# Taking 46 matmuls with unread products out of TensorE's waits between stages

## The chip, the cores and the metric

The kernel runs on the 8 cores of one Trainium2 chip. Each core has a TensorE (PE in the profile, with its weight loads shown as PEld), a VectorE (DVE), a ScalarE (ACT), a GpSimd (POOL) and a queue engine (SP) that issues transfers. The metric is the device time of one execution in microseconds, taken on the slowest of the 8 cores. No data passes between cores: each computes its own half of one sequence from beginning to end.

## The reference, cut to what matters

Four layers, each followed by a residual add and a LayerNorm, on x of shape (4, 512, 1024) in float32:

```
x = LN(x + x @ (weight * block_mask).T)
x = LN(x + (silu(x @ Wg.T) * (x @ Wu.T)) @ Wd.T)      # Wg, Wu, Wd from 4-bit codes and scales, 2752 wide
x = LN(x + attention(x; wq, wk, wv, wo))               # 32 heads of 32, rotary, causal
x = LN(x + x @ W.T + b + sum_e softmax_e(q.k) * (x @ A_e.T) @ B_e.T)
```

## The kernel before, in words

Two cores share a sequence: both compute all 512 tokens of the first two layers and all keys, and each takes 256 tokens ("own") of the queries and of what follows. A float32 product is made from two rounded parts of each operand (HI and LO) in three passes, so every product is three matmuls, each with a weight load of 128 columns.

The work stands in four blocks of instructions, one after the other: `first_layer` (layers one and two), `project_qkv`, `attention` and `output_and_lora`. In each block every engine has its own list of instructions, written out by hand, with semaphores between the engines. At the end of a block all engines meet: none begins its next list until all have come to the end of theirs. In the profile such a start is put down to "PEq" with the line of the block before.

The ends and beginnings of the blocks, where the change is:

- `first_layer` ends with the LayerNorm of the second layer. TensorE turns the last two columns of products (`turn(KT - 2)`, `turn(KT - 1)`, L710), VectorE adds them to x and computes the statistics (L92 to L115), ScalarE and VectorE normalize (L121, L127), TensorE transposes the four tiles of x into PSUM, 32 transposes in four groups (L790), and ScalarE (L510) and VectorE (L637) split each group into `xT`. The function `keep_busy(n)` (L773 to L776) issues n matmuls of 128x128 by 128x512 into `gate_up`, whose contents nobody reads afterwards; it is called with 24 between the turns and the transposes, and with 6 after the transposes.
- `project_qkv` takes 12 units of weight: queries and keys in turn (L1074; 48 matmuls of 256 columns for a unit of queries, 48 of 512 for a unit of keys), then four units of values (L1087). `rotate` on VectorE (L1015 to L1021) and `split_hi`, `split_lo` (L959, L1004) prepare the unit after next once a unit's products are there. After the last unit TensorE waits until the last but one is taken from PSUM, and issues 5 matmuls of 128x512 into the bank set that this frees (L1095 to L1097). ScalarE (L972) and VectorE (L1032) copy the last unit meanwhile.
- `attention` computes scores, exponentials and outputs per head. At its end TensorE issues 11 matmuls of 96x512 into `ps_k` (L1266 to L1268), while VectorE and ScalarE normalize and split the last two groups of outputs (L1192 to L1200, L1168).
- `output_and_lora` begins with 96 matmuls of 128x512 for the output projection of two tiles (L1518), with eight transposes between them (L1472), and goes on with the residual add (L1401), the LayerNorm and the fourth layer.

Of the kernel before, what the change touches and what calls it, by code (L numbers as in the profile page):

```python
# [24 lines left out]
P = 128  # L25
# [12 lines left out]
HEADS, HD = 32, 32  # L38
J = HD // 2
QK_GROUPS = 4  # L40
# [5 lines left out]
PART_ROWS, LOAD_STEPS = 3 * HD, 3 * 2 * 16  # L46
# [7 lines left out]
HI, LO = 0, 1  # L54
# [3 lines left out]
def flat(ap):  # L58
    return ap.rearrange("p a n -> p (a n)")
# [229 lines left out]
def first_layer(nc, x_in, weight, mask, codes, scales, other_mask, next_weight, x, xT, stage, wide, ident, ident_b, above_b, other_b):  # L289
# [12 lines left out]

    silu_at = {(max(2 * c + 3, 5 + c), 2): c for c in range(CH)}
    product_of = {u + 1: c for (u, _), c in silu_at.items()}
    last_unit = lambda j: UP_UNITS + (CH * j + CH - 1) // KT
    take_of = {last_unit(j) + 4: j for j in range(KT)}
    TURNED_EARLY = 6

    with ExitStack() as ctx:
# [4 lines left out]
        ps = ctx.enter_context(nc.psum_tensor("l0_ps", [P, TILES, D], F32))  # L314
# [7 lines left out]
        inter = sb("inter", [P, 2, CH, SEQ], F32R)  # L322
# [7 lines left out]
        gate_up = ps[:, FFN_PAIR, :].rearrange("p (m t) -> p m t", t=BANK)  # L330
# [41 lines left out]
        with nc.Block() as block:  # L372
# [290 lines left out]
            def _(pe):  # L663
# [40 lines left out]
                def turn(j):  # L704
                    pe.wait_ge(y_taken, j + 1)
                    if j >= TURNED_EARLY:

                        pe.wait_ge(added, j - TURNED_EARLY + 1)
                    for t in range(TILES):
                        m = nc.tensor.transpose(bank(j)[:, t, :], yT[:, j, t * P:(t + 1) * P], ident[:])  # L710
                    m.then_inc(y_turned, 1)
# [24 lines left out]
                half = lambda n: slice(n * SEQ // HALVES, (n + 1) * SEQ // HALVES)  # L736
# [14 lines left out]
                for u in range(UP_UNITS, UNITS):  # L751
                    pe.wait_ge(weights.w_lo, u + 1)
                    for k in range(KT):
# [9 lines left out]
                        for wa, wb in PASSES:  # L763
                            mm = nc.tensor.matmul(gate_up[:, (j + 1) % 2, :], w_unit(u, wa, k),  # L764
                                                  inter[:, wb, c, :], start=(c == 0 and (wa, wb) == PASSES[0]),
                                                  stop=(c == CH - 1 and (wa, wb) == PASSES[-1]))
                    mm.then_inc(unit_done, 1)
                    if u == UNITS - 3:

                        pe.wait_ge(weights.scaled, UNITS)  # L770
                        for j in range(TURNED_EARLY):
                            turn(j)
                def keep_busy(n):  # L773

                    for _ in range(n):
                        nc.tensor.matmul(gate_up[:, 0, :], inter[:, HI, 0, 0:P], inter[:, HI, 0, :], start=True, stop=True)  # L776

                turn(KT - 2)
                turn(KT - 1)
                keep_busy(24)  # L780
                for n, t in turns:
                    if t >= 2:
                        pe.wait_ge(ln.x_ready_v, t - 1)
# [5 lines left out]
                    for kt in range(KT):  # L789
                        m = nc.tensor.transpose(turned_tile(n)[:, kt, :], x[:, t, kt * P:(kt + 1) * P], ident[:])  # L790
                    m.then_inc(x2_turned, 1)
                keep_busy(6)
                pe.wait_ge(constants, 1)


# [95 lines left out]
def project_qkv(nc, xT, stage, wide, o_rows, weight, q_tables, k_tables, q_out, k_out, v_sb, q_sb, k_sb, maxima):  # L891
# [10 lines left out]
    with ExitStack() as ctx:  # L902
# [7 lines left out]
        ps = ctx.enter_context(nc.psum_tensor("qkv_ps", [P, 2, 2, BANK], F32))  # L910
# [4 lines left out]
        v_taken = [sem(f"v_taken{h}") for h in range(2)]  # L915
# [10 lines left out]
        def heads_at(u, t):  # L926
            h = (u - QK_UNITS) * TILES + t - (V_STEPS - AHEAD + 1)
            return range(max(h, 0), h + 1 if h < AHEAD - 2 else AHEAD)


        with nc.Block() as block:
# [124 lines left out]
            @block.tensor  # L1056
            def _(pe):
                own = lambda ap: ap.rearrange("p (a o t) -> p a o t", o=2, t=P)[:, :, 0, :]
                for u in range(UNITS):
                    s = u % 2  # L1060
                    if 2 <= u < QK_UNITS + 2:

                        pe.wait_ge(rotated, 6 * (u - 1))
                    elif u >= QK_UNITS + 2:
                        for bank in range(2):
                            pe.wait_ge(v_taken[bank], u - QK_UNITS - 1)
                    if u < QK_UNITS:
                        for kt in range(KT):
                            if u >= 2 and kt % (KT // 2) == 0:
                                pe.wait_ge(w_lo, 2 * (u - 2) + 1 + kt // (KT // 2))  # L1070
                            for ab in range(2):
                                for wa, wb in PASSES:
                                    tok = xT[:, wb, kt, :]
                                    mm = nc.tensor.matmul(ps[:, s, ab, 0:tokens(u)], w[:, s, wa, kt, ab, :],  # L1074
                                                          tok if of_keys(u) else own(tok),
                                                          start=(kt == 0 and (wa, wb) == PASSES[0]),
                                                          stop=(kt == KT - 1 and (wa, wb) == PASSES[-1]))
                    else:
                        pe.wait_ge(w_lo, 2 * (u - 2) + 2)
                        for t in range(TILES):  # L1080
                            for h in heads_at(u, t):
                                maxima.scores(pe, h)
                                if h == GROUP - 1:
                                    maxima.turn(pe, 0)
                            for kt in range(KT):
                                for wa, wb in PASSES:
                                    mm = nc.tensor.matmul(ps[:, s, t // 2, t % 2 * 2 * P:(t % 2 + 1) * 2 * P],  # L1087
                                                          xT[:, wa, kt, t * P:(t + 1) * P],
                                                          w[:, s, wb, kt].rearrange("p a i -> p (a i)"),
                                                          start=(kt == 0 and (wa, wb) == PASSES[0]),  # L1090
                                                          stop=(kt == KT - 1 and (wa, wb) == PASSES[-1]))
                    mm.then_inc(y_ready, 1)

                for half in range(2):
                    pe.wait_ge(v_taken[half], QK_GROUPS - 1)  # L1095
                for _ in range(5):
                    nc.tensor.matmul(ps[:, 0, 0, :], xT[:, HI, 0, 0:P], xT[:, HI, 0, :], start=True, stop=True)  # L1097


def attention(nc, maxima, q_in, k_in, q, k, v_sb, o_w, stage, o_wt, oT, next_weight):  # L1100

# [10 lines left out]
    with ExitStack() as ctx:  # L1112
# [7 lines left out]
        ps_k = ctx.enter_context(nc.psum_tensor("at_ps_k", [P, 2, TILES, OWN], F32))  # L1120
# [7 lines left out]
        with nc.Block() as block:  # L1128
# [91 lines left out]
            @block.tensor  # L1220
            def _(pe):
                def second_scores(i):
                    g, hh = i // GROUP, i % GROUP
                    if hh == 0:
                        pe.wait_ge(maxima.placed[g % 2], (g // 2 + 1) * 32)
                    if i >= 2:
                        pe.wait_ge(exp_ready, i - 1)
                    q_i, k_i = maxima.head(i, PART_ROWS + 1)
                    for t in range(TILES):
                        out = ps_k[:, i % 2, t, :]  # L1230
                        nc.tensor.matmul(out, k_i[:, t * P:(t + 1) * P], q_i, start=True, stop=True)
                        n = t // 2
                        m = maxima.mask(out[:, n * P:(n + 1) * P], t % 2, True)
                    m.then_inc(k_ready, 1)

                def outputs(f, t):

                    if t == 0:
                        pe.wait_ge(exp_ready, (f + 1) * FOUR)
                        if f >= 2:  # L1240
                            pe.wait_ge(o_ready, f - 1)
                    at, n = (t * OWN, OWN) if t < 2 else (2 * OWN + (t - 2) * P, P)
                    for which in range(2):
                        for j in range(FOUR):
                            i = f * FOUR + j
                            weights = ones[:] if which else v_sb[:, t, i * HD:(i + 1) * HD]

                            m = nc.tensor.matmul(ps_o[j * HD:(j + 1) * HD, f % 2, which, OWN - n:OWN], weights,
                                                 prob[:, i % PROBS, at:at + n], start=(t == which == 0),
                                                 stop=(t == TILES - 1), skip_group_check=True, tile_position=(0, j * HD))  # L1250
                    if t == TILES - 1:
                        m.then_inc(group_out, 1)

                pe.wait_ge(filled, 1)
                for i in range(HEADS):
                    second_scores(i)
                    if i + AHEAD < HEADS:
                        maxima.scores(pe, i + AHEAD)
                    if (i + AHEAD) % GROUP == GROUP - 1 and i + AHEAD < HEADS:
                        maxima.turn(pe, (i + AHEAD) // GROUP)  # L1260
                    if i >= FOUR:
                        outputs(i // FOUR - 1, i % FOUR)
                for t in range(TILES):
                    outputs(HEADS // FOUR - 1, t)

                q_i, k_i = maxima.head(HEADS - 1, PART_ROWS)  # L1266
                for _ in range(11):
                    nc.tensor.matmul(flat(ps_k[:, 0, 0:2, :]), k_i[:, 0:P], k_i, start=True, stop=True)  # L1268


def output_and_lora(nc, oT, o_wt, x, stage, wide, qhk_w, lin_w, bias, lora_b, ident, out):
# [394 lines left out]
```

## Time and profile before

| | |
|---|---|
| median of 3 runs | 784.67 us (782.27 to 791.69) |
| the profiled execution | 781.42 us |
| its span on the slowest core (core 5) | 779.6 us, so 1.8 us lie around the span |
| spans of the other seven cores | 768.5 to 775.7 us |
| TensorE matmul busy, core 5 | 708.8 us, 91% of the span |
| VectorE, ScalarE, GpSimd busy | 72%, 59%, 36% |

The profile is of one execution, and the time of the program is that of the core that ends last. TensorE's clock has two levels, 1.2 and 2.4 GHz; the profile gives the granted clock of a stretch as a share of the full one, so 0.50 is the lower level. A busy TensorE is not one that runs at its full clock.

### The profile page before, as it was taken

How to read it: one execution, taken by the hardware profiler on the slowest of the kernel's cores; microseconds unless marked ns; L12 is line 12 of the kernel's file. 1: busy time of each engine (PE TensorE's matmuls, PEld its weight loads, DVE VectorE, ACT ScalarE, POOL GpSimd, SP SyncE). 2: the span in 40 equal slices, each digit the busy share in tenths (PEclk: the TensorE clock that was granted, in tenths of full speed). 3: DMA queues.
4: the chain of work that ended last, by engine and by line, in shares of the span. 5: the costliest groups of instructions: out<-in, count | busy, mean ns of one | idle time of the engine just before them, and what ended most of it. 6: DMA issues, size and time to landing. Idle time of an engine off the chain costs nothing. (4 is left out here: it accounts for less than half of the span.)

```text
span 779.6 us, 10465 instructions; the slowest of 8 cores (768.5 to 779.6 us)
## 1 busy us (share of the span) xinstructions
PE 708.8 (91%) x4028; PEld 585.9 (75%) x4028; DVE 562.7 (72%) x697; ACT 462.7 (59%) x565; POOL 280.1 (36%) x189
## 2 busy tenths in 40 slices
PE   3897479999999999999999987998999999999985
PEld 2676468888888888887888766977998766667874
DVE  2459685999999999999988856577633366655656
ACT  4376385999999998999998623233320344443421
POOL 0003235877788777877656511300000000000110
PEclk9799699999999999999999998999999999999998
DMA  9935034676776766667776530679990255116301
GB/s 273 297 107 163 0 96 121 175 203 187 192 196 188 204 190 195 191 186 194 207 193 177 120 108 1 230 202 285 255 224 13 96 136 153 36 53 203 116 21 54
DMA packets 40753, 121.63 MB, mean 156 GB/s; under 512 B 5216, under 2 KB 10752, under 8 KB 39168
## 3 DMA queue, kind: packets, MB, share of 16 engines
q1 hardware_dynamic: 36288, 114.64, 52.6%
q10 hardware_dynamic: 4416, 6.33, 2.5%
q8 instruction: 32, 0.52, 0.3%
q14 instruction: 17, 0.14, 0.1%
HBM read 113.57 MB, written 7.34 MB: 155 GB/s over the span
## 5 line engine op out<-in xcount | busy, mean ns | idle before, releaser
L697 PE MATMUL l_ps<-xT,nf_w 128*128 128x512 f32 (+1 forms) x1080 | 238.9, 384 | 7.7 <-ACT l_act_g L449 2.8
L697 PEld LDWEIGHTS l_ps<-xT,nf_w 128*128 128x128 f32 x1080 | 198.8, 191 | 47.6 <-issue 6.3
L285 POOL TENSOR_TENSOR nf_w<-stage,nf_w 128x1024 fp32r<-128x1024 f32 x65 | 156.3, 2405 | 5.2
L283 POOL CAST nf_w<-stage 128x1024 fp32r<-128x1024 f32 x65 | 67.6, 1040 | 178.8 <-DVE stage L276 174.6
L764 PE MATMUL l_ps<-l_inter,nf_w 128*128 128x512 f32 x528 | 120.7, 390 | 0.4 <-POOL nf_w L285 0.4
L255 ACT ACTIVATE l_ps<-nf_code 128x1024 f32<-128x1024 int32 x122 | 119.6, 1014 | 1.5 <-DVE stage L259 1.4
L764 PEld LDWEIGHTS l_ps<-l_inter,nf_w 128*128 128x128 f32 x528 | 98.9, 188 | 21.7 <-POOL nf_w L285 1.3
L264 DVE SCALAR_TENSOR_TENSOR l_ps<-nf_below,l_ps 128x1024 f32<-128x1024 f32 x61 | 74.8, 1226 | 27.1 <-ACT l_ps L255 27.0
L1346 POOL TENSOR_TENSOR x<-x,lora_bias 128x1024 f32<-128x1024 f32 x2 | 5.7, 2862 | 243.7 <-PE lora_ps_y L1472 243.7
L270 DVE SCALAR_TENSOR_TENSOR l_ps<-stage,l_ps 128x1024 f32<-128x1024 f32 x61 | 75.0, 1229 | 6.7 <-DVE l_ps L264 0.5
L255 ACT ACTIVATE stage<-nf_code 128x1024 f32<-128x1024 int32 x65 | 68.4, 1053 | 13.6 <-DMA nf_code<-in_codes 13.4
L276 DVE TENSOR_TENSOR stage<-l_ps,nf_scale 128x1024 f32<-128x1024 f32 x61 | 74.7, 1224 | 2.1
L259 DVE SCALAR_TENSOR_TENSOR stage<-stage,l_ps 128x1024 f32<-128x1024 f32 x61 | 73.8, 1210 | 0.6 <-ACT l_ps L255 0.6
L1074 PE MATMUL qkv_ps<-xT,wide 128*128 128x512 f32 (+1 forms) x384 | 67.6, 337 | 5.1 <-DVE wide L1004 3.7
L1074 PEld LDWEIGHTS qkv_ps<-xT,wide 128*128 128x128 f32 x384 | 59.2, 190 | 13.5 <-issue 6.0
L255 ACT ACTIVATE nf_below<-nf_code 128x1024 f32<-128x1024 int32 x65 | 68.2, 1050 | 0.0
L867 DVE TENSOR_REDUCE max_top<-max_ps 128x1 f32<-128x256 f32 x64 | 34.5, 555 | 40.5 <-PE max_ps L836 40.5
L255 ACT ACTIVATE l_ps<-l_ps 128x1024 f32<-128x1024 f32 x61 | 61.7, 1012 | 0.0
L678 PE MATMUL l_ps<-l_w,xT 128*128 128x512 f32 x192 | 50.5, 426 | 8.1 <-DVE l_w L536 8.1
L678 PEld LDWEIGHTS l_ps<-l_w,xT 128*128 128x128 f32 x192 | 39.7, 209 | 17.9 <-issue 9.1
L1087 PE MATMUL qkv_ps<-wide,xT 128*128 128x256 f32 x384 | 49.8, 290 | 0.0
L1087 PEld LDWEIGHTS qkv_ps<-wide,xT 128*128 128x128 f32 x384 | 48.2, 197 | 0.1
(177 smaller groups left out, 908.1 us busy)
## 6 DMA issues: line engine op xcount, KB each, us to landing
nf_code<-in_codes SPq DMA_DIRECT2D x65, 512.0 KB, 5.0
nf_scale<-in_scales SPq DMA_DIRECT2D x130, 256.0 KB, 4.2
stage<-in_qkv_w SPq DMA_DIRECT2D x12, 1024.0 KB, 9.4
k<-between_k SPq DMA_DIRECT2D x24, 256.0 KB, 7.6
l_m_raw<-in_attn_mask SPq DMA_DIRECT2D x8, 512.0 KB, 11.8
l_w_raw<-in_attn_w SPq DMA_DIRECT2D x8, 512.0 KB, 9.1
between_k<-o_rows ACTq DMA_DIRECT2D x16, 256.0 KB
stage<-in_o_w SPq DMA_DIRECT2D x8, 512.0 KB, 7.2
```

The costliest lines, as they stand in the source:

```text
L255: a.activation(out, x, ACT.Prelu, bias=bias, scale=scale, alpha=alpha).then_inc(self.ramp_ready, 1)
L259: self.nc.vector.scalar_tensor_tensor(self.value(u), self.value(u), OUTER, self.first(u), ALU.max, ALU.add).then_inc(self.above_ready, 1)
L264: self.nc.vector.scalar_tensor_tensor(self.third(u), self.low(u), LOWER, self.third(u), ALU.min, ALU.add).then_inc(self.below_ready, 1)
L270: self.nc.vector.scalar_tensor_tensor(self.third(u), self.value(u), UPPER, self.third(u), ALU.max, ALU.add).then_inc(self.value_ready, 1)
L276: self.nc.vector.tensor_tensor(self.value(u), self.third(u), self.scale[:, u % 2, :], ALU.mult).then_inc(self.scaled, 1)
L283: self.nc.gpsimd.tensor_copy(slot[:, HI, :], self.value(u)).then_inc(self.w_hi, 1)
L285: self.nc.gpsimd.tensor_tensor(slot[:, LO, :], self.value(u), slot[:, HI, :].bitcast(F32), ALU.subtract).then_inc(self.w_lo, 1)
L678: mm = nc.tensor.matmul(ps[:, t, h * BANK:(h + 1) * BANK], xT[:, wa, kt, t * P:(t + 1) * P], w[:, wb, kt, h * BANK:(h + 1) * BANK], start= ...
L697: mm = nc.tensor.matmul(gate_up[:, m, tokens], w_unit(u, wa, kt), xT[:, wb, kt, tokens], start=(kt == 0 and (wa, wb) == PASSES[0]), stop=( ...
L764: mm = nc.tensor.matmul(gate_up[:, (j + 1) % 2, :], w_unit(u, wa, k), inter[:, wb, c, :], start=(c == 0 and (wa, wb) == PASSES[0]), stop=( ...
L1074: mm = nc.tensor.matmul(ps[:, s, ab, 0:tokens(u)], w[:, s, wa, kt, ab, :], tok if of_keys(u) else own(tok), start=(kt == 0 and (wa, wb) == ...
L1087: mm = nc.tensor.matmul(ps[:, s, t // 2, t % 2 * 2 * P:(t % 2 + 1) * 2 * P], xT[:, wa, kt, t * P:(t + 1) * P], w[:, s, wb, kt].rearrange(" ...
```

## The change

The function `keep_busy` and its two calls, the 5 matmuls at the end of `project_qkv` with the two waits ahead of them, and the 11 matmuls at the end of `attention` are deleted. Nothing is put in their place, and no other instruction is moved.

```
                 turn(KT - 2)
                 turn(KT - 1)
-                keep_busy(24)
                 for n, t in turns:
...
                     m.then_inc(x2_turned, 1)
-                keep_busy(6)
                 pe.wait_ge(constants, 1)
...
                     mm.then_inc(y_ready, 1)
 
-                for half in range(2):
-                    pe.wait_ge(v_taken[half], QK_GROUPS - 1)
-                for _ in range(5):
-                    nc.tensor.matmul(ps[:, 0, 0, :], xT[:, HI, 0, 0:P], xT[:, HI, 0, :], start=True, stop=True)
...
                 for t in range(TILES):
                     outputs(HEADS // FOUR - 1, t)
 
-                q_i, k_i = maxima.head(HEADS - 1, PART_ROWS)
-                for _ in range(11):
-                    nc.tensor.matmul(flat(ps_k[:, 0, 0:2, :]), k_i[:, 0:P], k_i, start=True, stop=True)
```

## Rows read from the trace of the kernel before

**Rows 1.** Spans and mean granted clock of two cores.
```profile
core 0: 775.7 us, clock 0.973
core 5: 779.6 us, clock 0.969
```

**Rows 2.** Removed matmuls by line, core 5: ns min/median/max, first and last start.
```profile
L776 PE MATMUL l_ps<-l_inter x30: 388/389/481, 466.4 to 483.3; 128*128 128x512 f32 x30
...
L1097 PE MATMUL qkv_ps<-xT x5: 389/396/398, 615.0 to 615.9; 128*128 128x512 f32 x5
...
L1268 PE MATMUL at_ps_k<-k x11: 388/389/500, 698.9 to 701.3; 96*128 96x512 f32 x11
```

**Rows 3.** Timeline of TensorE, core 5, second LayerNorm: start, length, instructions, idle before.
```profile
466.42 5.69 PE L776 MATMUL l_ps<-l_inter 128*128 128x512 f32 x24
475.90 6.38 PE L790 MATMUL l_ps<-ident,x 128*128 128x128 f32 x32 [3.78 <-DVE x L127]
482.03 1.64 PE L776 MATMUL l_ps<-l_inter 128*128 128x512 f32 x6
```

**Rows 4.** The same timeline, core 1, with the first query matmuls.
```profile
471.01 2.84 PE L790 MATMUL l_ps<-ident,x 128*128 128x128 f32 x24 [1.83 <-DVE x L127]
474.82 1.07 PE L790 MATMUL l_ps<-ident,x 128*128 128x128 f32 x8 [0.96 <-DVE xT L637]
...
478.52 7.82 PE L1074 MATMUL qkv_ps<-xT,wide 128*128 128x256 f32 x56 [1.24 <-PEq L372]
```

**Rows 5.** The same timeline, core 0.
```profile
474.52 5.38 PE L790 MATMUL l_ps<-ident,x 128*128 128x128 f32 x32 [3.08 <-DVE x L127]
...
482.79 3.46 PE L1074 MATMUL qkv_ps<-xT,wide 128*128 128x256 f32 x27 [1.49 <-PEq L372]
```

**Rows 6.** Busy time by stretch, core 5; PEclk (third number from the end) is the granted clock.
```profile
474.59:481.42 6.83, 5.52 (x26) 5.53 (x27) 3.86 (x6) 4.50 (x5) 0.00 (x0) 0.50 0.00 0
```

**Rows 7.** The same view, core 0.
```profile
474.93:478.35 3.42, 3.42 (x19) 3.42 (x18) 1.39 (x2) 2.57 (x3) 0.00 (x0) 0.50 0.00 0
```

**Rows 8.** The same view, core 1.
```profile
472.00:479.40 7.40, 5.19 (x38) 4.40 (x37) 5.20 (x5) 4.25 (x5) 0.92 (x1) 1.00 0.01 2
```

**Rows 9.** Timeline of TensorE, core 5, the first units of queries and keys.
```profile
485.04 22.63 PE L1074 MATMUL qkv_ps<-xT,wide 128*128 128x256 f32 x144 [1.37 <-PEq L372]
508.90 11.37 PE L1074 MATMUL qkv_ps<-xT,wide 128*128 128x512 f32 x50 [1.23 <-DVE wide L1004]
```

**Rows 10.** Timeline of TensorE, core 0, a unit of values in which the clock fell.
```profile
583.14 0.38 PE L851 MATMUL max_ps<-k,q 96*128 96x256 f32 x1 [1.75 <-DVE max_top L867]
...
584.20 4.60 PE L1087 MATMUL qkv_ps<-wide,xT 128*128 128x256 f32 x24
```

**Rows 11.** Timeline of all engines, core 5, from the last values to attention.
```profile
612.03 3.11 PE L1087 MATMUL qkv_ps<-wide,xT 128*128 128x256 f32 x24
...
614.98 1.33 PE L1097 MATMUL qkv_ps<-xT 128*128 128x512 f32 x5
615.18 0.59 ACT L972 COPY v<-qkv_ps 128x512 f32<-128x512 f32 x1 [7.49 <-PE qkv_ps L1087]
615.18 0.69 DVE L1032 COPY v<-qkv_ps 128x512 f32<-128x512 f32 x1 [2.23 <-PE qkv_ps L1087]
...
616.57 1.28 ACT L1162 ACT_TABLE_LOAD   x1 [0.80 <-PEq L931]
```

**Rows 12.** Timeline of all engines, core 5, the end of attention.
```profile
698.91 2.79 PE L1268 MATMUL at_ps_k<-k 96*128 96x512 f32 x11
...
702.23 0.42 DVE L1200 TENSOR_TENSOR o_rows<-at_o,o_rows 128x256 fp32r<-128x256 f32 x1 [0.47 <-ACT o_rows L1168]
```

**Rows 13.** The chain of work that ended last, core 5, in order of time: start, length, what.
```profile
702.97 19.33 PE lora_ps_y L1518 x84
...
723.17 2.77 PE lora_ps_y L1518 x12
...
725.97 1.24 DVE x L1401
```

More of the change, by code:

```diff
@@ L772, in _ @@
                             turn(j)
-                def keep_busy(n):
-                    for _ in range(n):
-                        nc.tensor.matmul(gate_up[:, 0, :], inter[:, HI, 0, 0:P], inter[:, HI, 0, :], start=True, stop=True)
                 turn(KT - 2)
                 turn(KT - 1)
-                keep_busy(24)
                 for n, t in turns:
@@ L791, in _ @@
                     m.then_inc(x2_turned, 1)
-                keep_busy(6)
                 pe.wait_ge(constants, 1)
@@ L1092, in _ @@
                     mm.then_inc(y_ready, 1)
[L1094 to L1097, printed above, removed]
 def attention(nc, maxima, q_in, k_in, q, k, v_sb, o_w, stage, o_wt, oT, next_weight):
@@ L1264, in _ @@
                     outputs(HEADS // FOUR - 1, t)
-                q_i, k_i = maxima.head(HEADS - 1, PART_ROWS)
-                for _ in range(11):
-                    nc.tensor.matmul(flat(ps_k[:, 0, 0:2, :]), k_i[:, 0:P], k_i, start=True, stop=True)
 def output_and_lora(nc, oT, o_wt, x, stage, wide, qhk_w, lin_w, bias, lora_b, ident, out):
```

## The prediction

> **What bounds the kernel now.** I read the cores first, then the removed lines, then TensorE's timeline around each of them, the granted clock of those stretches, and the chain of waits last. The time is that of core 5 in the profiled execution, 779.6 us of span, with core 0 next at 775.7 us [rows 1]. None of the removed matmuls releases anything by its product; what they can do is to hold TensorE's own list up, to keep the meeting of the engines at the end of a block waiting, and to change the clock at which the next work runs. There are three places, with 24 + 6, 5 and 11 matmuls [rows 2].
>
> At the first place TensorE has nothing to do while VectorE and ScalarE finish the LayerNorm: the 24 end at 472.1 us, the transposes begin at 475.90 us after 3.78 us of waiting for VectorE's normalized tile [rows 3]. At the second and third the other engines empty PSUM and split the last outputs. At each place the next block is bound by TensorE: it issues the first three units of `project_qkv` as one run of 144 matmuls without a wait, 22.63 us [rows 9], and the chain that ends last passes through the 96 matmuls of the output projection from 702.97 us to 725.94 us, and only then goes to VectorE's residual add at 725.97 us [rows 13]. A TensorE that starts these blocks at half clock delays everything behind it by what it loses.
>
> **What the removed matmuls hold up now.** The sum is made on core 5 of the profiled execution (781.42 us with the 1.8 us around the span).
>
> The 24: from 466.42 us to 472.11 us, while the transposes wait for VectorE until 475.90 us. On core 1, where they end closest to the transposes, 1.83 us are still idle [rows 4]. Taking them out gains nothing by itself.
>
> The 6: on core 5 they end at 483.67 us and the first query matmul starts at 485.04 us [rows 3, 9], 1.37 us later, behind the splits of ScalarE and VectorE. Nothing gained here either; the splits are the cover.
>
> The 5: they end at 616.31 us, ScalarE's copy at 615.77 us, VectorE's at 615.87 us, and all three engines begin `attention` from 616.57 us on [rows 11]. Here TensorE comes last to the meeting, by 616.31 - 615.87 = 0.44 us. Without the five, VectorE is last. The gain is between 0 and 0.44 us; I take 0.4, since nothing else is late by the rows, and it stays to the end because `attention` begins with TensorE's scores.
>
> The 11: they end at 701.70 us, VectorE's last subtraction at 702.65 us [rows 12]. No gain; VectorE covers them by 0.95 us.
>
> **What the clock will do.** The rows show a clock that falls after or in waits and comes back only after a stretch of work. On core 5 it fell at 474.59 us, 2.5 us after the 24 had ended, and was 0.50 until 481.42 us, 6.83 us [rows 6]. On core 0 it was 0.50 from 474.93 us to 478.35 us, 3.42 us [rows 7]. On core 1 it did not fall at all [rows 8]. In a unit of values on core 0, 1.75 us of waiting with short work behind them was enough: the next 24 matmuls took 4.60 us [rows 10], where the same 24 take 3.11 us at full clock [rows 11]. So one short fall costs 4.60 - 3.11 = 1.5 us, close to half of the 3.42 us of rows 7, and I price a fall at half of its length: 1.7 us for the short one of rows 7 and 3.4 us for the long one of rows 6. These are the bounds; a fall that begins in the idle time before the work costs only half of what is left when the work begins, as on core 5, where 481.42 - 475.90 = 5.52 us were left, 2.8 us.
>
> First place, the transposes. From their first to the first query matmul it is 478.52 - 471.01 = 7.51 us at full clock on core 1 [rows 4], 482.79 - 474.52 = 8.27 us with the short fall on core 0 [rows 5, 7], and 485.04 - 475.90 = 9.14 us with the long one on core 5 [rows 3, 6, 9]. Without the 24, TensorE is idle from 466.7 us to 475.90 us; every core should begin its transposes at half clock. The price is 0.8 to 1.6 us against a core that had none, and 0 to 0.9 us against a core that had the short fall; core 5 pays the most already. Bounds for the core that ends last: 0 and 1.6. I take 0.3: nothing for core 5, and 0 to 0.9 for core 0, which would end close behind or ahead of it.
>
> There is a rule that bears on when the clock comes back here. On core 5 it rose at 481.42 us [rows 6], and from 475.90 us until then TensorE had done nothing but transposes [rows 3]; on core 0 the same holds for the rise at 478.35 us [rows 5, 7]. The Trainium skill, TensorE: Matmul & The Clock Gate, section "Part 4: PE-mode transpose", says that transposes don't bring the full clock, since they are not counted as matmuls are. By that rule all 32 transposes would stay slow, and the price here would be the 1.6 us of the upper bound rather than 0.3. The trace differs for these float32 transposes, and I go by the trace.
>
> First place, the start of `project_qkv`. Without the 6, TensorE is idle from the last transpose to the first query matmul: 485.04 - 482.28 = 2.76 us on core 5 [rows 3, 9], 482.79 - 479.90 = 2.89 us on core 0 [rows 5], 478.52 - 475.89 = 2.63 us on core 1 [rows 4]. That is longer than the 1.75 us of rows 10, and it follows transposes that ran partly at half clock, so I expect the clock to be down at the start of the queries on most cores. What hides it? Nothing: the 144 matmuls run without a wait [rows 9], and VectorE's preparation of the next unit counts from TensorE's end of a unit, so the 1.23 us of waiting at 508.90 us move along with it. Bounds 0 and 3.4; between the short fall (1.7) and what core 5's long one had left (2.8) I take 2.2.
>
> Second place. Without the 5, TensorE is idle from 615.14 us to about 616.4 us, 1.2 us, with scores ahead and dense matmuls behind it. This is shorter than any wait that lowered the clock in these rows. I take 0; the upper bound is one short fall, 1.7 us.
>
> Third place. Without the 11, TensorE is idle from 698.9 us to 702.97 us, 4.1 us [rows 12, 13]. On core 5 an idle stretch of 3.78 us saw the clock fall [rows 3, 6]. I expect the fall on every core. The output projection then starts at half clock or drops to it within its first matmuls. Bounds 1.7 and 3.4 where it falls; I take 2.0, in the lower half, since no core in these rows had more than 5.52 us at half clock behind the start of its work (2.8) and core 0 had 3.8 (1.9). VectorE's and ScalarE's weight splits run beside it, but the add at 725.97 us waits for the last product [rows 13], and what follows counts from there.
>
> **The sum.** 0.3 + 2.2 - 0.4 + 0 + 2.0 = +4.1 us on the core that ends last: 781.4 becomes 785.5 us in a profiled execution like this one, and the median of 784.67 us becomes 788.8 us, 0.5% more. The profiled execution lies 3.25 us below the median; I carry the difference over, not the ratio. About 2% (16 us) is what a measurement of this kernel can tell from no change; its three runs lay 9 us apart, so the median of after can miss by 2 or 3 us.
>
> **The rivals.**
>
> Other side, not slower (0.10): the clock doesn't fall in these waits, or a fall is no dearer than the one that is paid now, and only the earlier meeting at 616 us is left. The deciding point is the 4.1 us before the output projection: if the clock is still full at 703 us there, this case holds. Its time is 784.7 - 0.4 = 784.3 us. For it speaks core 1, which kept its clock through 1.83 us of idleness and 2.6 us partly filled by the 6; against it, core 5's fall in 3.78 us.
>
> Only the long gap counts (0.13): the clock stays up in the 2.8 us ahead of the queries, and falls in the 4.1 us ahead of the output projection. Then 2.2 falls out: 0.3 - 0.4 + 2.0 = +1.9 us, 786.6 us. Against it speak rows 10, where 1.75 us of waiting did it. The Trainium skill's page TensorE: Matmul & The Clock Gate, section "Why this matters for your kernels", gives this rule: only idle gaps of some length between bursts of matmuls bring the clock down, and by its figure the gap ahead of the queries would be harmless and the last one not.
>
> Every fall is long, and `attention` begins with one too (0.14): 1.6 + 3.4 - 0.4 + 1.7 + 3.4 = +9.7 us, 794.4 us. For it speaks that the end is the worst of 8 cores, each with falls of its own length; against it, that the core with the dearest fall would have to be the one that is last already.
>
> The change makes no difference because something else meets the start of the queries, such as a table or weight that lands late: then 2.2 is hidden, which is the time of the second rival. The 22.63 us without a wait [rows 9] speak against it; I give it none of its own.
>
> **Chances and range.** Forecast 0.60, the rivals 0.10, 0.13 and 0.14, and 0.03 for something not seen. The range takes in the forecast, the second and the third rival, and cuts off the first and the scatter below it: 784.5 to 795 us. Slower by over 2% would be above 800.4 us: 0.02. Faster by over 2% has no mechanism: 0.01. Within 2%: 0.97.
>
> **What would show it.** The granted clock at 0.50 in the first 3 to 7 us of the queries and of the output projection, on most cores, and for the first 3 to 7 us of the transposes on all. The transposes' first to the first query 8.3 to 9.1 us on every core. The first 144 matmuls of `project_qkv` 24.3 us or more in place of 22.63. The start of `attention` about 0.7 us after the end of VectorE's copy. The 96 matmuls of the output projection with their transposes 24.7 us or more in place of 22.97. I would be wrong if the clock held at the last place, if the falls moved into places where VectorE hides them, or if falls elsewhere (the first 125 us, the values) came out otherwise in the runs, by more than these few microseconds.

## The result, and the profile after

The changed kernel takes 803.78 us (median of 4 runs, 801.92 to 806.8), the kernel before 787.11 us over its 4 runs (782.27 to 791.69). The ratio is 1.0205, with a 95% interval of 1.0113 to 1.0297: slower by 16 us (9 to 23 us by the interval), where the prediction had 4 us and a range that ended at 795 us. Ratios here and below leave out executions in which the cores of a die ran disturbed, and since such cores have spans and mean clocks (0.93 to 0.94) like those of the cores that the change slows, an execution or two with the effect may have been left out with them.

The cores tell where to look. This is the view of the cores of the changed kernel (span, mean granted clock):

```profile
core 0: 780.8 us, clock 0.962
core 1: 800.9 us, clock 0.937
core 2: 776.8 us, clock 0.973
core 3: 782.4 us, clock 0.966
core 4: 792.5 us, clock 0.941
core 5: 782.5 us, clock 0.966
core 6: 778.4 us, clock 0.961
core 7: 803.8 us, clock 0.940
```

Five cores lie between 776.8 and 782.5 us, each 3 to 10 us above the same core of before (768.5 to 779.6 us). Three lie 19 to 32 us above it, at a mean clock of about 0.94. The next view is busy time by stretch of core 7; the columns are PE, PEld, DVE, ACT, POOL, then the granted clock, the DMA share and GB/s:

```profile
623.28:625.00 1.72, 1.72 (x14) 1.38 (x15) 0.18 (x1) 1.56 (x2) 0.00 (x0) 1.00 0.40 98
625.00:665.98 40.98, 40.20 (x230) 25.64 (x229) 15.33 (x24) 10.77 (x24) 0.00 (x0) 0.50 0.37 106
665.98:670.00 4.02, 4.02 (x48) 2.97 (x50) 1.83 (x4) 2.50 (x5) 0.00 (x0) 1.00 0.00 0
```

The same view of core 4 and of core 1:

```profile
613.10:654.10 41.00, 40.22 (x229) 25.58 (x227) 15.21 (x24) 10.66 (x24) 0.00 (x0) 0.50 0.37 103
```
```profile
622.10:663.10 41.00, 40.22 (x230) 25.65 (x229) 15.39 (x24) 10.82 (x24) 0.00 (x0) 0.50 0.40 110
```

On all three cores the clock falls to 1.2 GHz 1.7 to 1.9 us after the first score of the attention and stays there for 41 us, with a TensorE that is busy for 40.2 of them: a PE row full of nines is no sign of a full clock. What it does in that time is seen in the count: 230 matmuls in 41 us, where core 5 of the kernel before did 397 in its first 41 us of attention (clock 0.96 there):

```profile
616.78:657.76 40.98, 39.21 (x397) 27.03 (x397) 24.14 (x39) 19.23 (x39) 0.00 (x0) 0.96 0.64 178
```

What it costs is read from the first and the last start of the score matmuls, of core 7 and then of core 2 of the changed kernel:

```profile
L1219 PE MATMUL at_ps_k<-q,k x128: 362/364/583, 623.3 to 717.8; 97*128 97x256 f32 x128
```
```profile
L1219 PE MATMUL at_ps_k<-q,k x128: 362/364/385, 614.4 to 690.8; 97*128 97x256 f32 x128
```

94.5 us against 76.4 us: 18.1 us of one core, somewhat under half of the 41. In the kernel before, this stretch took 76.4 us on core 7 (612.73 to 689.17 us). Core 7's span grew by 30 us in all; of the other 12 us, 4.5 had arisen ahead of the transposes (473.73 to 478.18 us), where the change does nothing, 5.1 came between the first query and the first score, with falls of the clock at 549.9 and 590.9 us in places that the change doesn't touch, and 2.4 at the two other places. So some 10 of the 30 us of this one core, the slowest of one execution, arose in places that the change doesn't touch.

How the long stretch begins. The timeline of all engines on core 7, the answer to [rows 11]:

```profile
622.09 0.59 ACT L965 COPY v<-qkv_ps 128x512 f32<-128x512 f32 x1 [7.48 <-PE qkv_ps L1080]
622.09 0.69 DVE L1025 COPY v<-qkv_ps 128x512 f32<-128x512 f32 x1 [2.23 <-PE qkv_ps L1080]
...
623.07 1.28 ACT L1150 ACT_TABLE_LOAD   x1 [0.39 <-PEq L924]
...
623.28 0.38 PE L1219 MATMUL at_ps_k<-q,k 97*128 97x256 f32 x1 [1.22 <-DVE at_ones L1176]
```

The meeting of the engines is now 0.29 us after VectorE's copy (623.07 - 622.78) instead of 0.70: the predicted gain is there. TensorE is idle for 1.22 us, as predicted. And the clock falls 1.7 us into the scores.

The other two places, as the timeline of core 2 and the chain of core 7 show them (the answers to [rows 5, 9] and [rows 13]):

```profile
473.84 5.98 PE L784 MATMUL l_ps<-ident,x 128*128 128x128 f32 x32 [7.92 <-DVE x L127]
482.72 25.30 PE L1067 MATMUL qkv_ps<-xT,wide 128*128 128x256 f32 x144 [2.90 <-PEq L372]
```
```profile
726.04 20.92 PE lora_ps_y L1502 x84
...
747.84 2.76 PE lora_ps_y L1502 x12
...
750.62 1.24 DVE x L1385
```

The transposes start at half clock, and from their start to the first query it is 8.88 us on core 2 and 8.55 to 9.15 us over all eight cores. The 144 matmuls take 25.3 us on cores 1 and 2, 24.1 on core 0 and 23.9 on core 4 in place of 22.63, and 22.64 or 22.65 on the other four: the clock was down at the queries on cores 0, 1, 2 and 4 and up on the rest. The output projection takes 24.5 us on core 7 and up to 25.3 on the others in place of 23.0, and the clock was down at or soon after its start on all eight cores.

### The profile page after: what moved, and what is told of

It is laid out like the page before. It is cut to its first block and busy times, and to the rows that moved or that the text cites. A ratio compares the mean times of both kernels' runs of the same rounds, so it can differ in the third digit from the quotient of the medians.

```text
span 803.8 us, 10372 instructions; the slowest of 8 cores (776.8 to 803.8 us)
## 1 busy us (share of the span) xinstructions
PE 719.0 (89%) x3982; PEld 589.3 (73%) x3982; DVE 563.1 (70%) x697; ACT 462.5 (58%) x565; POOL 280.0 (35%) x189
```

## The experiments

**One place at a time.** Four kernels, each with a part of the change. Without the 5 alone:

```
-                for half in range(2):
-                    pe.wait_ge(v_taken[half], QK_GROUPS - 1)
-                for _ in range(5):
-                    nc.tensor.matmul(ps[:, 0, 0, :], xT[:, HI, 0, 0:P], xT[:, HI, 0, :], start=True, stop=True)
```

> Only the 5 matmuls between the values and the attention are gone; the 24, 6 and 11 stay. Theory A (the 1.2 us wait ahead of the attention lowers the clock there, and the attention's short matmuls don't bring it back for some 41 us): on some cores the granted clock is 0.50 for 41 us from shortly after the attention's start, such a core's span is 17 to 20 us longer, and since the slowest of eight cores counts, the median is 12 to 20 us above before. Theory B (the loss is the sum of ordinary falls at all three places): at most 2 us above before, no half-clock stretch longer than 7 us in the attention.

It had three cores with a long stretch of half clock from the attention's start: cores 6 and 7 for 41.0 us, core 3 for 13.7 us. Core 7, busy time by stretch:

```profile
606.50:608.20 1.70, 1.70 (x14) 1.36 (x15) 0.17 (x1) 1.53 (x2) 0.00 (x0) 1.00 0.52 140
608.20:649.20 41.00, 40.22 (x230) 25.65 (x229) 15.35 (x24) 10.78 (x24) 0.00 (x0) 0.50 0.36 104
```

Only one of its six executions can be compared, at 792.32 us, against 778.9, 779.35 and 782.96 us of the kernel before in the same session: some 12 us, a figure that rests on one execution. The kernel is measured once more below. Theory A holds on the stretches already; theory B allowed none over 7 us.

The reverse, the 5 kept and the rest gone:

```
-                keep_busy(24)
...
-                keep_busy(6)
...
-                for _ in range(11):
-                    nc.tensor.matmul(flat(ps_k[:, 0, 0:2, :]), k_i[:, 0:P], k_i, start=True, stop=True)
```

> The 24, the 6 and the 11 are gone, the 5 stay. Theory A: no core has the long half-clock stretch in the attention; what is left is what the prediction had summed for the other two places, 0.3 + 2.2 + 2.0, so 3 to 7 us above before. Theory B: nearly all of the loss stays, 12 us or more above before.

Ratio 1.0048 (0.9978 to 1.0117), 3.8 us, at most 9 by the interval. No core fell at the attention's start. Core 3, for one, kept its full clock through it:

```profile
618.00:692.00 74.00, 70.76 (x791) 48.75 (x794) 45.87 (x69) 36.07 (x75) 0.00 (x0) 1.00 0.42 120
```

With 5 of the 46 put back three quarters of the loss are gone by the middle values; that the long stretches are gone is seen in the traces and doesn't hang on the interval. Then the other two places by themselves; first the two calls of `keep_busy` deleted:

```
-                keep_busy(24)
...
-                keep_busy(6)
```

> Only the 24 and the 6 at the second LayerNorm are gone. Theory A: 1 to 4 us above before, with half-clock stretches in the transposes on all cores and at the start of the queries on most. Theory B: 6 us or more.

Ratio 1.0022 (0.9954 to 1.009), 1.7 us, half clock on all eight cores in the transposes and on six at the queries. Then the 11:

```
-                for _ in range(11):
-                    nc.tensor.matmul(flat(ps_k[:, 0, 0:2, :]), k_i[:, 0:P], k_i, start=True, stop=True)
```

> Only the 11 ahead of the output projection are gone. Theory A: 1.7 to 2.4 us above before, half clock for 3.4 to 5 us at the start of the output projection on every core. Theory B: 4 us or more.

Ratio 1.0017 (0.9967 to 1.0068), 1.3 us, half clock on all eight cores about the start of the output projection, for 3.4 us on six and 6.8 us on two. Each of these intervals holds 1, so the sizes are known only to within several microseconds, and the 1.3 us lie below the 1.7 to 2.4 that theory A had. Both places together are the kernel with the 5 kept, 3.8 us and no more than 9.

**Can dense work end the long stretch?** The 5 are gone, and 16 matmuls of 128x512 stand ahead of the third head:

```
                 for i in range(HEADS):
+                    if i == 2:
+                        for _ in range(16):
+                            nc.tensor.matmul(flat(ps_o[:, 1]), oT[:, LO, 0, 0:P], flat(oT[:, LO, 0:2, :]), start=True, stop=True)
                     second_scores(i)
```

> The 5 are gone as in the kernel without them, and 16 matmuls of 128x512 whose products nobody reads stand in the attention ahead of its third head. Theory A1 (the long half-clock stretch is one the attention's short matmuls can't leave, and dense ones can): no half-clock stretch in the attention is longer than some 10 us on any core, and none of the 41 us kind; the 16 cost 3.7 us at full clock and 7 us at half, so undisturbed cores end 3 to 8 us later than before, not 16 to 20. Theory A2 (once fallen there, the clock stays down for a fixed 41 us whatever runs): some core still has 41 us at 0.50, and such cores are 20 us or more later than before.

Three of eight cores fell again, 1.6 to 1.9 us after the first score, and all three were back after 6.8 us. Core 5, its stretches and then TensorE's timeline:

```profile
619.20:620.99 1.79, 1.78 (x15) 1.44 (x15) 0.24 (x1) 1.63 (x3) 0.00 (x0) 0.99 0.52 156
620.99:627.82 6.83, 6.83 (x26) 5.28 (x24) 1.99 (x4) 1.20 (x4) 0.00 (x0) 0.50 0.69 270
```
```profile
624.00 0.31 PE L836 MATMUL max_ps<-other_b,ident_b 128*128 128x128 bf16 x1
624.07 5.65 PE L1254 MATMUL at_ps_o<-o_rows 128*128 128x512 f32 x16
629.56 0.28 PE L1227 MATMUL at_ps_k<-q,k 97*128 97x256 f32 x1
```

The clock rose at 627.82 us, in the middle of the 16, and stayed up when the scores went on; on the other two cores it rose within the 16 as well. The ratio to before is 1.0047 (0.9997 to 1.0096): 3.7 us, which is the price of the 16 themselves (80.1 us from first to last score on the cores that didn't fall, in place of 76.4). A1 holds, A2 falls: the low clock isn't held for a fixed time. A clock that falls here stays down with the attention's first work behind it, scores of 97 and 96 rows with masks of 128x128 in bf16 between, and comes back with dense matmuls.

**Where must the dense matmuls stand?** The 5 moved behind the meeting of the engines:

```
+                for _ in range(5):
+                    nc.tensor.matmul(flat(ps_o[:, 1]), oT[:, LO, 0, 0:P], flat(oT[:, LO, 0:2, :]), start=True, stop=True)
                 pe.wait_ge(filled, 1)
```

> The 5 are moved behind the meeting of the engines: TensorE is idle for 1.2 us, then issues 5 matmuls of 128x512, then the scores. Theory A3 (it is the amount of dense work around the wait that counts): no long half-clock stretch, and the time is 0.5 to 2 us above before (5 x 0.23 = 1.2 us later, 0.44 us won at the meeting). Theory A4 (the 1.2 us of idleness itself lowers the clock): long stretches as without the five, cores of 790 us and more.

No fall at the attention's start on any core. TensorE was idle for 1.05 us, then issued the 5 (1.39 us), so the idle time was nearly that of the changed kernel (1.22 us). It isn't the wait that lowers the clock by itself, but the wait with the attention's light work right behind it. On the clock A3 holds and A4 falls. The time came out at 0.9962 (0.9934 to 0.999) of before, faster than A3 had it, so the same kernel was measured again:

> The 5 behind the meeting of the engines, once more: the first run came out 0.4% below before, where 0.5 to 2 us above was expected. If that was chance, 0 to 2 us above before; if the late ones do more than the early ones, again 2 to 3 us below. No long half-clock stretch.

Ratio 1.0012 (0.9979 to 1.0045), and again no fall at the start on any of eight cores. The gain didn't come back; early or late, five matmuls keep the clock, and no difference in time between the two is shown.

**Fewer ahead of the meeting.**

```
-                for _ in range(5):
+                for _ in range(3):
```

> 3 in place of the 5. TensorE then ends them just before the copies of the values, so by the term of the prediction 0.4 us are won at the meeting of the engines and the idle time ahead of the attention stays 0.5 us. Same as before within 1 us, no long half-clock stretch. If the number of dense matmuls counts more than the gap, a core or two has the 41 us stretch.

Ratio 0.9973 (0.9942 to 1.0003), no fall at the attention's start. The meeting of the engines on core 5, to be held against [rows 11]:

```profile
614.89 0.86 PE L1097 MATMUL qkv_ps<-xT 128*128 128x512 f32 x3
615.09 0.59 ACT L972 COPY v<-qkv_ps 128x512 f32<-128x512 f32 x1 [7.49 <-PE qkv_ps L1087]
615.10 0.69 DVE L1032 COPY v<-qkv_ps 128x512 f32<-128x512 f32 x1 [2.23 <-PE qkv_ps L1087]
616.07 1.28 ACT L1162 ACT_TABLE_LOAD   x1 [0.39 <-PEq L931]
```

From VectorE's copy to ScalarE's first instruction it is 0.28 us in place of 0.70: the 0.4 us of the prediction are real, and with three matmuls, which leave TensorE idle for 0.53 us, no core lost its clock. Whether the whole time gains can't be told from the interval.

**More of all.** 32 for 24, 3 for 5 and 15 for 11:

```
-                keep_busy(24)
+                keep_busy(32)
...
-                for _ in range(11):
+                for _ in range(15):
```

> 32 in place of the 24, 3 in place of the 5, 15 in place of the 11. If half clock in the transposes costs what the prediction took (0.8 to 1.6 us), and the longer filling keeps it full on more cores, 0.4 to 1.5 us below before; on a core where the LayerNorm is early the 32 end 0.07 us ahead of the transposes. Rival: the added ones delay the transposes or the meeting of the engines, and nothing is won.

Ratio 0.9996 (0.9933 to 1.0059). Four cores still fell at the transposes, each for 3.4 us, where five had before, one of them for 6.8. Inconclusive.

**The long stretch once more, and both kinds together.**

> The kernel without the 5 alone, once more, for its ratio and for eight more cores to look at. Theory A: two to four cores of eight fall for 41 us in the attention, the time is 10 to 16 us above before (ratio 1.012 to 1.02). If the long fall of the first run was chance, less than 3 us.

Ratio 1.0104 (1.0019 to 1.0188), 8.2 us. Three of eight cores fell again, but for 13.7 us each and none for 41, and the ratio lies below the 1.012 that theory A had as its least: that cores fall and lose time was forecast rightly, the length of the falls and the size of the loss weren't. The profiled execution was a cheap one (787.36 us). The ratio rests on two more, of 797.15 and 798.82 us, of which no trace is kept: in the second, one core stands out alone (797.0 us at a clock of 0.951), in the first the two neighbours 2 and 3 do (795.3 and 791.3 us at 0.94), which leaves its cause open. Core 4:

```profile
618.80:621.00 2.20, 2.16 (x17) 1.75 (x17) 0.63 (x2) 1.98 (x3) 0.00 (x0) 1.00 0.62 212
621.00:634.70 13.70, 13.70 (x71) 9.38 (x69) 6.08 (x10) 4.42 (x9) 0.00 (x0) 0.50 0.70 206
```

With 3 ahead of the meeting and 5 behind it:

> 3 ahead of the meeting of the engines and 5 behind it. If the first score of the attention counts more than the 1.2 us that the 5 cost, faster than before by 1 to 3 us; by the sum of durations alone 0.4 - 1.2, that is 0.8 us above before. No long half-clock stretch.

Ratio 0.9988 (0.9943 to 1.0032), no fall at the start; the interval holds both of the times that were expected. No version is shown to beat the kernel before: the one interval that lies below 1 (around 0.9962) didn't come out again.

**All the falls at the attention's start, counted** from the granted clock of every core of every profiled execution (fall, after the first score; length):

```
changed kernel          1.7, 1.9, 1.7 us    41.0, 41.0, 41.0 us   (3 of 8 cores)
without the 5           2.2, 1.8, 1.7       13.7, 41.0, 41.0      (3 of 8)
without the 5, again    2.2, 2.4, 1.9       13.7, 13.7, 13.7      (3 of 8)
16 ahead of the third   1.6, 1.8, 1.9        6.8,  6.8,  6.8      (3 of 8)
all nine kernels with 3 or 5 there (before or behind the meeting): none on 72 cores
```

A fall for 13.7 us costs 6.3 us (first to last score 82.7 us on core 4 of the second run, against 76.4). With 5 long falls on 24 cores without the burst, the chance that at least one of eight cores has one is 1 - (19/24)^8 = 0.85, an estimate that takes the cores as independent; in the three profiled executions it was two of three. That is how a fall on one core in five becomes the time of the kernel.

The same wait with the same work behind it left 20 of these 32 cores at full clock. What decides for a core isn't shown.

## Why the prediction was wrong

Its own steps, in its order:

- That the 24, the 6 and the 11 hold nothing up, and that the 5 hold the meeting of the engines up by 0.44 us: right, 0.41 us on core 7 after and 0.42 with 3 matmuls.
- First place, 0.3 + 2.2 us: the mechanism as described, 1.7 us measured, within an interval far wider than that. The distance from transposes to queries was 8.55 to 9.15 us, forecast 8.3 to 9.1. That the queries start at half clock on most cores held on four of eight in the changed kernel and on six without the 30. The 144 matmuls, forecast at 24.3 us or more, reached that on two cores of eight. On core 7, the slowest of the profiled execution, the transposes cost 1.0 us more than before (8.55 against 7.51 us to the first query) and the queries nothing.
- The clock rose during transposes again. On core 7 TensorE did nothing else from 478.2 us on, at half clock until 481.6 us by this row, and the clock was full from then:

```profile
478.20:481.60 3.40, 3.40 (x16) 3.40 (x17) 1.01 (x2) 2.49 (x3) 0.00 (x0) 0.50 0.00 0
```

  For these float32 transposes the trace stands against the rule on transposes that the prediction took from the Trainium skill (TensorE: Matmul & The Clock Gate, "Part 4: PE-mode transpose") and set aside.
- Third place, 2.0 us: 1.3 us measured for the whole time (the interval holds 0), the fall on all eight cores, and 24.5 to 25.3 us for the output projection, forecast 24.7 or more.
- Second place: "I take 0; the upper bound is one short fall, 1.7 us." This is the step that failed. Removing the 5 costs 8 to 12 us by itself by the two measurements, and the kernel with the 5 kept loses 3.8 us in place of 16. The size of the gap (1.2 us) was right. Two things were wrong in what was made of it. The gap was compared with other waits, and not together with the work behind it. And a fall was priced by the lengths of falls that had dense work or transposes behind them (3.4 and 6.8 us), which was carried over to a stage with light work, where it lasts 13.7 or 41 us and costs 6.3 or 18.1 us. That the sum for the other two places (4.5 us) lies close to their 3.8 us can be luck: the interval runs from -1.7 to 9.2 us.
- The third rival put a fall into the attention, but at 1.7 us; so even the worst case added up to 794.4 us.
- That the end is the worst of eight cores was named and used only to add fractions. It makes a dear fall on one core in five the rule.

The trace of before held a warning that the prediction didn't read. It is the busy time of core 5 in the attention, far from any meeting of engines:

```profile
649.00:655.00 6.00, 5.01 (x37) 2.91 (x35) 2.49 (x4) 1.65 (x4) 0.00 (x0) 0.76 0.97 244
```

A TensorE that is busy for 5.01 of 6.00 us lost its clock here for 3.4 us, from 652.09 us on. Just ahead of the fall stands the longest wait of this part, of 0.99 us:

```profile
651.58 0.44 PE L873 MATMUL max_ps<-ident,max_top 128*128 128x128 f32 x2 [0.99 <-DVE max_top L867]
```

That is shorter than the 1.2 us which the prediction called "shorter than any wait that lowered the clock in these rows": a short wait among light matmuls had lowered it already, though on one core of eight only. Four of the experiments' traces have the same, a fall for 3.4 us right behind this wait or the next one like it (core 4 without the 30, core 2 without the 11, core 1 with the 16, core 0 with the late 5 the second time). All five came back after 3.4 us with nothing but the attention's own work behind them, which here holds the output matmuls (L1248) too. So it isn't all of the attention that keeps a fallen clock down, but what follows its start.

The Trainium skill, Trainium Kernel Development and Optimization, section "Best Practices", has it that distance to the roofline is judged by MFU (the share of the peak rate reached) and the busy share of LDWEIGHTS, not by that of matmuls. The trace agrees that matmul busy time misleads: PE is busy for 98% of the long stretch at half clock and for 96% of the like one at full. The LDWEIGHTS share hardly tells them apart here either: PEld is busy for 25.64 of 40.98 us, 63%, against 27.03 of 40.98, 66%.

What stays open: why a fallen clock comes back after 13.7 us on some cores and 41 us on others. The nine cores without the burst show that the short kind had its fall 1.92 to 2.35 us after the first score and the long kind 1.69 to 1.86, and all nine rose while output matmuls were running: the short ones in the first group of them (L1244, to 628.3 us on core 3 of the first run without the 5), the long ones all at the same place, 241 matmuls after the first score. The long ones had gone through earlier groups of outputs without rising, so that the outputs end it where they fall right is a guess that no run tested. Which property of the scores (rows, columns, bf16 masks) makes them light wasn't tried either.

## What to carry to other kernels

Filling matmuls in a wait are worth what the work behind the wait can't repair: ahead of dense matmuls a lost clock came back in 3.4 to 6.8 us and cost 1 to 3 us, ahead of light ones it stayed away for up to 41 us and cost 18. Price a fall by how long the next stage takes to win the clock back, not by the length of the gap, and look for falls inside that stage in the trace before. Where the slowest of several cores sets the time, ask for the chance that any of them is hit.

## What the runs showed of the hardware

TensorE's clock has a state that depends on its past: the same start of the attention ran at 2.4 GHz on one core and at 1.2 GHz on another for 41 us, with the same instructions and a TensorE busy for 98% of the time at the low level and 96% at the high one. It left the low level 3.8 us into a run of dense 128x512 matmuls (624.07 to 627.82 us), and then kept the high one through the light work of the attention. With 3 or 5 dense matmuls in the wait or right behind it (0.9 to 1.4 us) none of 72 cores lost it at the attention's start, where 12 of 32 did without them.
